# TensorE's instruction stream cut into aligned lines that end in hinted branches

## The chip, the cores and the metric

The kernel runs on one core of a Trainium2 chip. The metric is the device time of one execution in microseconds (us); the median of the runs shown is compared. TensorE (PE) does the matrix products, VectorE (DVE) and ScalarE (ACT) carry results out of PSUM, SyncE (SP) issues the DMAs.

## The reference

For each of 512 samples there is a feature matrix of 200 fields by 64. Each field has its own 64x64 weight. The weights turn the features into a second matrix, and the output is the product of the two, field against field (512 x 200 x 200, float32):

```
r_feature (512, 200, 64), weight (200, 64, 64)
bilinear = einsum('bie,ied->bid', feature, weight)
out      = einsum('bid,bjd->bij', bilinear, feature)
```

## The kernel before

The batch is cut into 4 groups of 128 samples; the two halves of a group sit on the upper and the lower 64 partitions. Fields 0 to 191 are cut into 3 chunks of 64, and the last 8 are the tail. Work comes in units, 252 of them, and each unit writes one of 4 pairs of PSUM banks in turn:

- `mix` (L197, 48 units of 32 products): 16 fields of a chunk times their weights, each a product of 64x64 with 64 columns. ACT and DVE copy the result into `mixed`.
- `score` (L228, 192 units of 8 products): for 4 samples of each half, the mixed chunk against all 200 fields, each 64x64 with 200 columns. A unit's 800 columns go to `tile` by one copy, by ACT or DVE in turn (L270).
- `tail_mix` (L215, 4 units of 16 products) and `tail` (L244, 8 units of 64 products): the same for the last 8 fields.

`walk` (L47) writes the order out by hand and is the same for every engine: the units of a chunk's scores, with the mixes of the next chunk put between them at fixed places. TensorE's program is this walk, fully unrolled: 3648 calls of `matmul`. Each becomes two LDWEIGHTS and two MATMULs, so that the trace has 7296 of each. Ahead of a unit TensorE waits for its banks to be copied out (`wait_banks`), sometimes for `mixed` or for a load.

Nothing in this program branches. An instruction is 64 bytes, and the program is read from memory while it runs. The trace shows that reading as packets of 16 KB, which is 256 instructions; the texts below call such a piece a line. SyncE sends 100 output transfers of 800 KB (they use 6 slots of `tile` in turn), and in between the loads of the next group's features: all of it shares the DMA engines with the reading of instructions.

Of the kernel before, what the change touches and what calls it, by code (L numbers as in the profile page):

```python
# [38 lines left out]
def half_rows(h):  # L39
    return slice(h * EMB, (h + 1) * EMB)  # L40


def next_chunk(g, c):
    return (g, c + 1) if c + 1 < CHUNKS else (g + 1, 0)


def walk(score, tail, mix, tail_mix):  # L47


    n = 0  # L50
    for m in range(MIX_UNITS):
        mix(n, 0, 0, m)
        n += 1
    for g in range(GROUPS):
        for c in range(CHUNKS):
            for t in range(TILES):
                for u in range(2):
                    score(n, g, c, t, u)
                    n += 1
                if c == 1 and t in TAIL_AFTER:  # L60
                    tail(n, g, TAIL_AFTER.index(t))
                    n += 1
                to, chunk = next_chunk(g, c)
                if t in MIX_AFTER and to < GROUPS:
                    mix(n, to, chunk, MIX_AFTER.index(t))
                    n += 1
                if c == 0 and t == TAIL_MIX_AFTER:
                    tail_mix(n, g)
                    n += 1
# [33 lines left out]
TILE_OF = {tile: k for k, tile in enumerate(OUT_TILES)}  # L103


def build(nc, x, weight, out, out_tail):
    sb = lambda name, shape: nc.alloc_sbuf_tensor(name, shape, F32)
    w_sb = sb("w_sb", [128, FIELDS, EMB])
# [16 lines left out]
    def load_part0(eng, g, n):  # L125
        size = QUADS // PART0_LOADS
        quads = slice(n * size, (n + 1) * size)
        eng.dma_start(x_sb[:, 2 * (g % 2), quads], x[g, 0, :, quads]).then_inc(part0_loaded[g % 2], 16)  # L128

    def load_part1(eng, g, p):  # L130
        quads = slice(p * PIECE_QUADS, (p + 1) * PIECE_QUADS)
        eng.dma_start(x_sb[:, 1, quads], x[g, 1, :, quads]).then_inc(part1_loaded[p], 16)

    with nc.Block() as block:

        @block.sync
        def _(sp):
            def load_w(n):
                a, b = W_PIECES[n]
                sp.dma_start(w_sb[:, a:b, :], weight[:, a:b, :]).then_inc(w_loaded[n], 16)  # L140

            for n in range(PART0_LOADS):
                load_part0(sp, 0, n)
            load_w(0)
            for p in range(PIECES):
                load_part1(sp, 0, p)
            load_w(1)
            load_w(2)
            for k, (kind, g, *rest) in enumerate(OUT_TILES):
                for e in range(2):  # L150
                    n = NUMBER[("tail", g, e) if kind == "tail" else ("score", g, *rest, e)]
                    sp.wait_ge(copied[e], COPIES[n][e])
                to = out_tail[g] if kind == "tail" else out[g, rest[0], rest[1]]
                sp.dma_start(to, tile[:, k % SLOTS]).then_inc(slot_out[k % SLOTS], 16)
                if kind == "score" and g + 1 < GROUPS:
                    c, t = rest
                    if c == 0 and t % 2 == 1:

                        load_part0(sp, g + 1, t // 2)
                    if c == CHUNKS - 1:  # L160

                        load_part1(sp, g + 1, t)
            for s in range(SLOTS):
                sp.wait_ge(slot_out[s], 16 * len(range(s, len(OUT_TILES), SLOTS)))
# [4 lines left out]

        @block.tensor  # L170
        def _(pe):
            def wait_banks(n):

                if n >= BANK_PAIRS:
                    old = n - BANK_PAIRS
                    for e in range(2):
                        if old == 0 or COPIES[old][e] > COPIES[old - 1][e]:
                            pe.wait_ge(copied[e], COPIES[old][e])

            def wait_copies(n):  # L180
                for e in range(2):
                    pe.wait_ge(copied[e], COPIES[n][e])

            def wait_part0(g):
                pe.wait_ge(part0_loaded[g % 2], 16 * PART0_LOADS * (g // 2 + 1))

            def wait_part1(g, p):
                pe.wait_ge(part1_loaded[p], 16 * (g + 1))

            def x_field(g, h, field):  # L190
                part = 1 if field >= PART else 2 * (g % 2)
                return x_sb[half_rows(h), part, :, field % PART, :]

            def x_sample(g, h, quad, pair):
                return x_sb[half_rows(h), g % 2:g % 2 + 2, quad, :, pair]

            def mix(n, g, c, m):  # L197
                wait_banks(n)
                wait_part0(g)
                pe.wait_ge(w_loaded[c], 16)  # L200
                first = c * CHUNK + m * MIX_FIELDS
                if first + MIX_FIELDS > PART:
                    for p in range(PIECES):
                        wait_part1(g, p)
                bank = n % BANK_PAIRS * 2
                for r in range(BANK_FIELDS):
                    for swap in range(2):
                        field = first + swap * BANK_FIELDS + r
                        for h in range(HALVES):
                            last = nc.tensor.matmul(  # L210
                                psum[half_rows(h ^ swap), bank + swap, r * HALF_SAMPLES:(r + 1) * HALF_SAMPLES],
                                w_sb[half_rows(h), field, :], x_field(g, h, field), start=True, stop=True)
                last.then_inc(unit_ready, 1)

            def tail_mix(n, g):  # L215
                wait_banks(n)
                pe.wait_ge(w_loaded[CHUNKS - 1], 16)
                for p in range(PIECES):
                    wait_part1(g, p)
                for r in range(TAIL):  # L220
                    for h in range(HALVES):
                        last = nc.tensor.matmul(  # L222
                            psum[half_rows(h), n % BANK_PAIRS * 2, r * HALF_SAMPLES:(r + 1) * HALF_SAMPLES],
                            w_sb[half_rows(h), TAIL_FIRST + r, :], x_field(g, h, TAIL_FIRST + r),
                            start=True, stop=True)
                last.then_inc(unit_ready, 1)

            def score(n, g, c, t, u):  # L228
                wait_banks(n)
                if t == 0 and u == 0:  # L230
                    wait_copies(NUMBER["mix", g, c, MIX_UNITS - 1])
                if c == 0 and u == 0:
                    wait_part1(g, t)
                for a in range(2):
                    quad = 4 * t + 2 * u + a
                    for pair in range(2):
                        for h in range(HALVES):
                            last = nc.tensor.matmul(  # L238
                                psum[half_rows(pair), n % BANK_PAIRS * 2 + h, a * FIELDS:(a + 1) * FIELDS],
                                mixed[half_rows(h), (CHUNKS * g + c) % 2, quad, :, pair],  # L240
                                x_sample(g, h, quad, pair), start=True, stop=True)
                last.then_inc(unit_ready, 1)

            def tail(n, g, e):  # L244
                wait_banks(n)
                if e == 0:
                    pe.wait_ge(zeroed, 1)
                    wait_copies(NUMBER["tail_mix", g])
                for piece in range(2):
                    for b in range(4):  # L250
                        for tile4 in range(4):
                            four = 8 * e + 4 * piece + tile4
                            for h in range(HALVES):
                                weights = tails[half_rows(h), four].rearrange("p b w -> p (b w)")
                                last = nc.tensor.matmul(  # L255
                                    psum[tile4 * TAIL_TILE:(tile4 + 1) * TAIL_TILE, n % BANK_PAIRS * 2 + h,
                                         piece * FIELDS:(piece + 1) * FIELDS],
                                    weights[:, b * TAIL_TILE:(b + 1) * TAIL_TILE],
                                    x_sample(g, h, 2 * four + b // 2, b % 2), start=b == 0, stop=b == 3)
                last.then_inc(unit_ready, 1)  # L260

            walk(score, tail, mix, tail_mix)

        def copies(eng, copy, engine):

# [77 lines left out]
```

## Time and profile before

| what | value |
|---|---|
| median of 3 runs | 347.33 us (344.71 to 351.31) |
| the profiled execution | 347.19 us |
| its span, first to last instruction | 345.4 us |
| PE busy | 250.5 us, 73% |
| DVE busy, ACT busy | 148.4 us, 128.3 us |
| DMA, mean | 335 GB/s |
| granted TensorE clock, mean | 0.930 |

The span leaves 1.8 us of the profiled execution outside. Busy time is an average over stages; "issue" in a row means that the engine waited for nothing that the profile shows (no semaphore, no transfer of the kernel). A DMA share above 1.00 comes from the overlap of packets on one engine and means that the engines are full.

### The profile page before, as it was taken

What the parts mean: (1) busy time and instruction counts of PE and PEld (TensorE: products, weight loads), DVE (VectorE), ACT (ScalarE), POOL (GpSimd) and SP (SyncE); (2) the same over time, 40 slices, a digit from 0 to 9 for tenths busy, and PEclk for the clock granted to TensorE, in tenths of its full rate; (3) what the DMA queues carried; (4) which work ended last, traced back from release to release, by engine and by line L of the source; (5) the groups of instructions that cost most, each with busy time, mean ns of one, the idle gap of its engine ahead of it and who ended that gap; (6) DMA issues with size and microseconds to landing.
All of it is one profiled execution on the core that took longest, in us unless ns stands there. A gap on an engine that the chain in (4) does not pass through costs nothing.

```text
span 345.4 us, 15674 instructions
## 1 busy us (share of the span) xinstructions
PE 250.5 (73%) x7296; PEld 221.2 (64%) x7296; DVE 148.4 (43%) x172; ACT 128.3 (37%) x177; POOL 2.4 (1%) x5
## 2 busy tenths in 40 slices
PE   0167679599967674969785967869985877987870
PEld 0156668378867573748775957748875766766760
DVE  0042455136634541605563553504653554635550
ACT  1032426045524422314452443403553444442540
POOL 2000000000000000000000000000000000000000
PEclk9987899899989988989998798989999999999995
DMA  7999998847999997757799999964899997746796
GB/s 302 423 426 423 400 368 280 331 193 289 351 409 399 395 388 261 236 242 291 300 374 418 395 366 421 306 286 194 335 373 390 407 386 312 289 199 260 284 408 286
DMA packets 21808, 115.70 MB, mean 335 GB/s; under 512 B 2416, under 2 KB 2416, under 8 KB 21360
## 3 DMA queue, kind: packets, MB, share of 16 engines
q1 hardware_dynamic: 21744, 114.70, 84.6%
q8 instruction: 58, 0.95, 1.1%
q14 instruction: 6, 0.05, 0.0%
HBM read 32.77 MB, written 81.92 MB: 332 GB/s over the span
## 4 chain that ended last, share of the span: by engine, by line
PE 72%; issue 19%; DMA 4%; DVE 1%; SPq 1%; ACT 1%
PE psum L238 46%; PE psum L210 16%; PE psum L255 9%; DMA w_sb<-w_dram 4%; PE psum L222 1%; DVE tile L270 1%; SPq L128 1%; ACT mixed L291 1%
## 5 line engine op out<-in xcount | busy, mean ns | idle before, releaser
L238 PE MATMUL psum<-x_sb,mixed 64*64 64x200 f32 x3072 | 173.2, 357 | 32.9 <-issue 29.5
L238 PEld LDWEIGHTS psum<-x_sb,mixed 64*64 64x64 f32 x3072 | 141.4, 143 | 49.5 <-issue 41.2
L270 DVE COPY tile<-psum 128x800 f32<-128x800 f32 x100 | 99.2, 992 | 141.2 <-PE psum L238 128.9
L270 ACT COPY tile<-psum 128x800 f32<-128x800 f32 x100 | 82.7, 827 | 117.2 <-PE psum L238 85.5
L210 PE MATMUL psum<-x_sb,w_sb 64*64 64x64 f32 x3072 | 67.7, 228 | 37.3 <-issue 21.3
L210 PEld LDWEIGHTS psum<-x_sb,w_sb 64*64 64x64 f32 x3072 | 65.6, 140 | 40.6 <-issue 39.5
L291 DVE COPY mixed<-psum 64x512 f32<-64x512 f32 x48 | 33.1, 689 | 28.2 <-PE psum L210 26.9
L291 ACT COPY mixed<-psum 64x512 f32<-64x512 f32 x48 | 27.9, 581 | 43.6 <-PE psum L210 43.0
L255 PE MATMUL psum<-x_sb,tails 64*32 64x200 f32 x1024 | 32.6, 377 | 13.0 <-issue 13.0
L255 PEld LDWEIGHTS psum<-x_sb,tails 64*32 64x32 f32 x1024 | 22.6, 115 | 21.7 <-issue 18.3
L293 ACT COPY mixed<-psum 128x512 f32<-128x512 f32 x24 | 14.1, 587 | 44.3 <-PE psum L210 44.2
L293 DVE COPY mixed<-psum 128x512 f32<-128x512 f32 x24 | 16.6, 692 | 17.6 <-PE psum L210 17.6
L222 PE MATMUL psum<-x_sb,w_sb 64*64 64x64 f32 x128 | 4.6, 220 | 0.5
L222 PEld LDWEIGHTS psum<-x_sb,w_sb 64*64 64x64 f32 x128 | 4.2, 132 | 0.9 <-issue 0.9
L300 ACT COPY tails<-psum 128x512 f32<-128x512 f32 x4 | 2.3, 586 | 0.3
L168 POOL MEMSET tails<- 128x2560 f32 x1 | 2.2, 2232 | 0.3 <-POOLq L324 0.3
L293 ACT ACT_TABLE_LOAD x1 | 1.3, 1283 | 0.7 <-PEq L324 0.7
L324 POOL MEMSET const-bfloat16-1.0<- 128x1 bf16 x1 | 0.1, 103 | 0.0
L324 POOL MEMSET const-uint8-127<- 128x1 uint8 x1 | 0.1, 102 | 0.0
L324 POOL MEMSET const-float32-0.0<- 128x1 f32 x1 | 0.1, 100 | 0.2 <-issue 0.2
L324 POOL MEMSET const-float32-1.0<- 128x1 f32 x1 | 0.1, 100 | 0.0
## 6 DMA issues: line engine op xcount, KB each, us to landing
out_dram<-tile SPq DMA_DIRECT2D x96, 800.0 KB, 6.3
x_sb<-x_dram SPq DMA_DIRECT2D x16, 800.0 KB, 8.7
x_sb<-x_dram SPq DMA_DIRECT2D x32, 400.0 KB, 7.7
w_sb<-w_dram SPq DMA_DIRECT2D x2, 2048.0 KB, 16.7
out_tail_dram<-tile SPq DMA_DIRECT2D x4, 800.0 KB, 4.5
w_sb<-w_dram SPq DMA_DIRECT2D x1, 2304.0 KB, 22.5
```

The lines of the kernel that those rows point to most:

```text
L128: eng.dma_start(x_sb[:, 2 * (g % 2), quads], x[g, 0, :, quads]).then_inc(part0_loaded[g % 2], 16)
L168: nc.gpsimd.memset(tails[:], 0.0).then_inc(zeroed, 1)
L210: last = nc.tensor.matmul(psum[half_rows(h ^ swap), bank + swap, r * HALF_SAMPLES:(r + 1) * HALF_SAMPLES], w_sb[half_rows(h), field, :], x ...
L222: last = nc.tensor.matmul(psum[half_rows(h), n % BANK_PAIRS * 2, r * HALF_SAMPLES:(r + 1) * HALF_SAMPLES], w_sb[half_rows(h), TAIL_FIRST + ...
L238: last = nc.tensor.matmul(psum[half_rows(pair), n % BANK_PAIRS * 2 + h, a * FIELDS:(a + 1) * FIELDS], mixed[half_rows(h), (CHUNKS * g + c) ...
L255: last = nc.tensor.matmul(psum[tile4 * TAIL_TILE:(tile4 + 1) * TAIL_TILE, n % BANK_PAIRS * 2 + h, piece * FIELDS:(piece + 1) * FIELDS], we ...
L270: copy(tile[:, k % SLOTS, engine], psum[:, bank:bank + 2, 0:2 * FIELDS]).then_inc(copied[engine], 1)
L291: copy(to[half_rows(h)], source[half_rows(1 - h)]).then_inc(copied[engine], 1)
L293: copy(to, source).then_inc(copied[engine], 1)
L300: copy(tails[:, :, :, 0:TAIL], source).then_inc(copied[engine], 1)
L324: nc = bacc.Bacc("TRN2", target_bir_lowering=False, num_devices=1)
```

## The change

TensorE's instructions are put into lines by hand. Every line begins at a multiple of 256 instructions (`addr_align`). Its first instruction is a hint that names a branch; the branch is the last instruction of the same line and goes to the start of the next. The helper counts 3 instructions for a unit's waits and 4 for a `matmul`, and ends a line when the next piece would take it past 244. The space between the branch and the next multiple of 256 isn't executed. The products, their order and their waits stay as they are, and so do the programs of the other engines.

```
+class Lines:
+    SIZE, MATMUL, WAITS, ROOM = 256, 4, 3, 244
+
+    def __init__(self, nc, pe):
+        self.nc, self.pe, self.count = nc, pe, 0
+        pe.br("pe_line0")
+        self.begin()
+
+    def begin(self):
+        name = f"pe_line{self.count}"
+        self.pe.addr_align(self.SIZE, 0, 0)
+        self.nc.switch_bb(name)
+        self.hint = self.pe.mark_branch_hint_location()
+        self.used = 1
+        self.count += 1
+
+    def take(self, size):
+        if self.used + size > self.ROOM:
+            self.pe.br(f"pe_line{self.count}").branch_hint(self.hint)
+            self.begin()
+        self.used += size
+
+    def end(self):
+        self.pe.br("pe_end").branch_hint(self.hint)
+        self.nc.switch_bb("pe_end")
...
         @block.tensor
         def _(pe):
+            lines = Lines(nc, pe)
...
             def score(n, g, c, t, u):
+                lines.take(lines.WAITS)
                 wait_banks(n)
...
                         for h in range(HALVES):
+                            lines.take(lines.MATMUL)
                             last = nc.tensor.matmul(
...
             walk(score, tail, mix, tail_mix)
+            lines.end()
```

`mix`, `tail_mix` and `tail` get the same two calls as `score`.

## Rows read from the trace of the kernel before

**Rows 1.** The page: the span, and the busy time of PE.

```profile
span 345.4 us, 15674 instructions
PE 250.5 (73%) x7296; PEld 221.2 (64%) x7296; DVE 148.4 (43%) x172; ACT 128.3 (37%) x177; POOL 2.4 (1%) x5
```

**Rows 2.** The chain that ended last: shares of the span by engine.

```profile
PE 72%; issue 19%; DMA 4%; DVE 1%; SPq 1%; ACT 1%
```

**Rows 3.** Waits of PE: us in total, times, longest.

```profile
PE psum L238 <- issue: 29.5, 17, 4.5
PE psum L210 <- issue: 21.3, 14, 3.1
PE psum L210 <- DMA w_sb<-w_dram: 16.0, 1, 16.0
PE psum L255 <- issue: 13.0, 6, 3.9
PE psum L238 <- ACT mixed L291: 3.4, 2, 2.0
```

**Rows 4.** DMA queues: packets, MB, share of 16 engines' span.

```profile
q1 hardware_dynamic: 21744, 114.70, 84.6%
q8 instruction: 58, 0.95, 1.1%
```

**Rows 5.** Stretches from one resumption to a later one (length, busy, clock, DMA share, GB/s).

```profile
254.49:260.78 6.29, 4.26 (x127) 3.84 (x127) 2.66 (x3) 2.82 (x4) 0.00 (x0) 1.00 1.02 415
260.78:267.07 6.29, 4.31 (x127) 3.85 (x127) 3.36 (x4) 2.24 (x3) 0.00 (x0) 1.00 1.02 385
267.07:272.80 5.73, 4.50 (x127) 3.81 (x126) 2.67 (x3) 2.81 (x4) 0.00 (x0) 1.00 1.02 403
272.80:278.61 5.81, 4.05 (x127) 3.68 (x127) 3.36 (x4) 2.24 (x3) 0.00 (x0) 1.00 1.03 412
245.00:250.00 5.00, 5.00 (x151) 4.39 (x154) 2.89 (x4) 2.82 (x4) 0.00 (x0) 1.00 0.76 299
292.98:302.10 9.12, 8.44 (x251) 7.03 (x252) 5.34 (x6) 3.90 (x5) 0.00 (x0) 1.00 0.68 271
```

**Rows 6.** Timeline of PE at the start (start, us, what, idle before).

```profile
15.99 5.43 PE L210 MATMUL psum<-x_sb,w_sb 64*64 64x64 f32 x221 [15.99 <-DMA w_sb<-w_dram]
23.82 1.33 PE L210 MATMUL psum<-x_sb,w_sb 64*64 64x64 f32 x35 [2.40 <-issue]
```

**Rows 7.** DMA queues of 0 to 20.4 us, then of 20.4 to 23.8 us.

```profile
q1 hardware_dynamic: 1483, 7.56, 91.6%
...
q1 hardware_dynamic: 407, 1.49, 108.6%
q8 instruction: 1, 0.02, 2.0%
```

**Rows 8.** DMA queues of 254.5 to 258.3 us, then of 258.3 to 259.3 us.

```profile
q1 hardware_dynamic: 400, 1.60, 103.7%
...
q1 hardware_dynamic: 77, 0.39, 97.2%
q8 instruction: 1, 0.02, 5.5%
```

**Rows 9.** DMA queues of 136.5 to 137.7 us, then of 137.7 to 138.9 us.

```profile
q1 hardware_dynamic: 12, 0.06, 11.6%
...
q8 instruction: 1, 0.02, 5.6%
```

**Rows 10.** Timeline of PE: the stop ahead of 136.51 us.

```profile
136.51 5.30 PE L238 MATMUL psum<-x_sb,mixed 64*64 64x200 f32 x80 [4.47 <-issue]
```

**Rows 11.** The chain in order of time, 255 to 261 us: start, us, what.

```profile
256.37 0.90 PE psum L210 x46
...
257.38 1.37 PE psum L238 x28
258.75 2.03 issue
```

More of the change, by code:

```diff
@@ L215, in tail_mix @@
             def tail_mix(n, g):
+                lines.take(lines.WAITS)
                 wait_banks(n)
@@ L221, in tail_mix @@
                     for h in range(HALVES):
+                        lines.take(lines.MATMUL)
                         last = nc.tensor.matmul(
@@ L228, in score @@
             def score(n, g, c, t, u):
+                lines.take(lines.WAITS)
                 wait_banks(n)
@@ L237, in score @@
                         for h in range(HALVES):
+                            lines.take(lines.MATMUL)
                             last = nc.tensor.matmul(
@@ L244, in tail @@
             def tail(n, g, e):
+                lines.take(lines.WAITS)
                 wait_banks(n)
@@ L254, in tail @@
                                 weights = tails[half_rows(h), four].rearrange("p b w -> p (b w)")
+                                lines.take(lines.MATMUL)
                                 last = nc.tensor.matmul(
```

## The prediction

> **What bounds the kernel now.** I read the chain of waits first. PE holds 72% of it and "issue" 19%; copies and output transfers hardly appear [rows 2]. So TensorE sets the end, by its work and by stops that no semaphore and no transfer of the kernel explains. The table of waits gives their size: 29.5 + 21.3 + 13.0 = 63.8 us in 37 stops, none longer than 4.5 us. Real waits are small beside it: 16.0 us for the first weights, 3.4 us for copies [rows 3].
>
> What is the engine waiting for? Count products between stops. In the stretch after 254.49 us TensorE stops and resumes every 127 MATMULs (a product that lies on an edge is counted on both sides), four times in a row [rows 5]. A MATMUL and its LDWEIGHTS are two instructions, so about 126 pairs and a few waits are 256 instructions, one line. The queue that carries "instruction" packets of 16 KB had 58 packets in the run [rows 4], and 58 x 256 = 14,848 just covers the 14,592 MATMULs and LDWEIGHTS [rows 1] and 256 more for waits and prologue. So the stops are waits for the next line.
>
> When does the fetch of a line begin? At the start TensorE did 221 MATMULs and then stood for 2.40 us [rows 6]. Up to 20.4 us no instruction packet moved, and then one did [rows 7]: two lines were there at launch, and the third was asked for only about when the second was entered. The stretches after 254.49 us say the same: no such packet in the first 3.8 us after the resumption, one in the next us, and the resumption at 260.78 [rows 5, 8]. With the DMA engines nearly idle it is shorter: TensorE resumed at 136.51, the engines were 12% busy, and the packet of the next line was moving between 137.7 and 138.9 [rows 9, 10]. In the 1.2 us before that packet it can't have gone through half a line, since 46 products took 0.90 us at the fastest pace of the kernel, 20 ns each [rows 11]. So the request goes out on entry to a line or within its first instructions, it is for the line directly behind, and what varies is how long it stands behind the bulk transfers. I call the time from the entry of one line until the next is usable L: 6.29, 6.29, 5.73 and 5.81 us, mean 6.0, where the DMA share is 1.02 [rows 5]. At a share of 0.68, 251 MATMULs (two lines) took 9.12 us with 8.44 busy, so L is at most about 4.6 there; at 0.76 five us passed with no stop [rows 5]. A line takes the larger of L and its own work, which is 4.05 to 4.50 us in those four stretches.
>
> [...]
>
> **The change, part by part.** *More lines.* The helper's own arithmetic over `walk`: a line holds 1 for the hint, 3 for each unit and 4 for each product up to 244. Going through the 252 units with it gives 64 lines of 57.0 products on average, 114 MATMULs. Now a line holds 3648 / 58 = 62.9, 126 MATMULs. With the prologue's line there will be 65 fetches in place of 58. That is the expensive part. Where lines are bound by L, each line costs L whatever is in it. About 37 of 57 boundaries have a stop [rows 3]; scaled to 64 lines that is 37 x 64 / 57 = 41.5, so 4.5 more bound lines at 6.0 us = +27 us, while the work of unbound lines is only cut differently. Some lines that just hid their fetch no longer do (their work falls from about 4.3 to 3.9 us): I leave them inside the range, up to +6.
>
> *Relief.* The bytes stay, so a longer run loads the DMA engines less. q1 and q8 fill 85.7% of the span [rows 4]; at +5% it is 81.6%. Between the share of 1.02 with L = 6.0 and 0.68 with L = 4.6 at most, L falls by 1.4 per 0.34, or 4.1 us per unit. So 0.041 x 4.1 = 0.17 us a line, times 64 = -11 us. This is the softest term; its ends are 0 and -16.
>
> *Hint and branch.* Two instructions more for each line, 128 in all. The trace has neither. The near row for a plain instruction is the 20 ns for two at the fastest pace, 10 ns each [rows 11], so at least 1.3 us in all if nothing hides them; the longest thing that a boundary does beside the packet is the 1.5 us between the packet (by 259.3) and the resumption at 260.78 [rows 5, 8]. A branch that went through that again in 41.5 lines would cost +62; boundaries without a stop pass unseen today, so nothing speaks for it, and I keep a fifth, 0.3 us, as the far end. While TensorE has instructions in its queue they are hidden; in a bound line the request has gone out already at the entry, and the hint lies beside the fetch. A pair is seen only where the fetch is late: I take 41.5 x about 0.04 = +2 us, with ends 0 and +12 (0.3 us in each bound line). [...]
>
> *What the hint can fetch.* It stands first in a line and names a branch whose target is the line directly behind, the very one that is fetched in sequence, and it is executed no sooner than the line is entered. By the rows the request goes out then anyway. So I cost its gain at nothing; this is the choice on which the sign hangs. [...]
>
> *Start.* TensorE's code begins on a fresh line. It has 114 to 118 MATMULs and the next as many, against 221 before the first stop now [rows 6]: some 10 products, 0.2 us. Nothing.
>
> Other engines keep their programs. ACT and DVE follow TensorE; a slower TensorE moves their waits, and output slots only get freer.
>
> Sum against the profiled execution: 347.2 + 27 - 11 + 2 = 365; this counts all bound lines at the L of the fullest stretches. The stops' mean is 63.8 / 37 = 1.7 us on a work of 4.3 [rows 3, 5], so a mean bound line is nearer 5.7, not 6.0: -1.4, and lines of slow products (the tail's, and those at the lower clock) gain nothing from being shorter: -2. I take 361 us. The profiled execution (347.19) is the median of the runs (347.33), so nothing is to be shifted. Own range: all terms at their kind ends 347 + 20 - 16 = 351, at their hard ends 347 + 33 + 12 - 8 = 384; the ends won't meet, so 351 to 377.
>
> **The rivals.**
> *A. The hint lets the fetch run further ahead* (two lines instead of one, or a request that overtakes). For it: the hint is an extra request, and the launch shows two lines resident, so a place for one exists beside the line in use. Against: the rows show the request already at the entry. Price: two lines of work, 8 us, cover the L of 6.0, so most of the 63.8 us go and a span of 282 us is left. But the transfers need 0.857 x 345.4 = 296 us of full engines [rows 1, 4], and they cannot be full in the first 3 us or at the end: 305 at the least. With fewer stops DMA is fuller and L longer, so 316 us, between 305 and 335.
>
> *B. It ends slower still: the same line is fetched twice.* Place: every entry, where the sequential request and the hint's go out together and stand one behind the other in the queue of instruction packets. An instruction packet took about 1 us (one of 16 engines for 5.5% of 1 us x 16 = 0.9 us) [rows 8]. In 41.5 bound lines that is +37 us on top of 361: 400 us. It decides once q8 shows about 130 packets. A branch that drops a fetch under way and starts it anew would cost a whole L per bound line, 200 us and more; I give this little.
>
> *C. The change doesn't do what it says:* branch or hint is dropped in building, or has no effect, and only the aligned lines remain. That is the forecast less the hint and branch: 359.
>
> **How the numbers follow.** Forecast 0.53, A 0.28, B 0.11, C 0.08. A measurement of this kernel tells about 2% from no change (340.4 to 354.3 us). The forecast and C put about a fifth of their mass below 354, A almost none above 340: faster 0.28, same 0.13, slower 0.59. The likeliest case's own range is 351 to 377. The range for the whole leaves out most of B above and the best of A below: 311 to 380 us.
>
> **What the profile would show.** Right: 64 to 66 packets on q8; stops every 114 MATMULs or so, 40 or more of them; "issue" at 75 to 90 us in the waits; in full stretches the same 5.7 to 6.3 us from one resumption to the next with fewer MATMULs in it; the DMA mean at about 322 GB/s. A: "issue" under 30 us, an instruction packet before the first line is used up, DMA share near 1.00 in most stretches, and waits for output slots on ACT and DVE. B: some 130 packets. C: 65 packets and the same pace. The prediction is wrong if the request of a line in sequence goes out later than its entry in most lines, or if the hint can ask for a line that the sequence would not have asked for yet.

## The result and the profile after

The changed kernel takes 415.53 us (median of 4 runs, 412.03 to 421.39) against 347.79 us: 1.195 times as long, 95% interval 1.177 to 1.213. The forecast was 361 us, with a range of 311 to 380. Some executions of a kernel here are slower for no reason in its code (hint_mid below ran in 366.76 to 377.70 us); the times are medians of all runs, the ratios and their intervals come from the undisturbed runs alone.

The page of the changed kernel, with its chain (shares of the span by engine) and its instruction queue:

```profile
span 410.2 us, 15802 instructions
PE 278.8 (68%) x7296; PEld 245.5 (60%) x7296; DVE 148.8 (36%) x172; ACT 128.1 (31%) x177; POOL 2.4 (1%) x5
...
q8 instruction: 59, 0.97, 1.0%
...
PE 68%; issue 26%; DMA 3%; ACT 0%; SPq 0%; DVE 0%
```

Its waits of PE, and one line of the view by source for the branches and one for the hints (TensorE's sequencer; shortest, median and longest in ns):

```profile
PE psum L245 <- issue: 46.9, 20, 5.9
PE psum L277 <- issue: 38.3, 18, 5.7
PE psum L296 <- issue: 18.6, 8, 4.5
PE psum L259 <- issue: 1.1, 2, 0.9
...
L128 PEldq COMPARE_BRANCH  x63: 176/181/1916, 18.6 to 397.1; - x63
L121 PEldq BRANCH_PREFETCH_HINT  x64: 31/31/50, 0.8 to 397.4; - x64
```

Three things stand out. The program has 128 instructions more than before (15,802 against 15,674), 64 hints and 64 branches, but 59 packets of instructions and not 65: *the lines are still full*. And the stops came to 104.9 us in 48 places (46.9 + 38.3 + 18.6 + 1.1) where 63.8 in 37 stood in [rows 3]. That is 41.1 of the 64.8 us by which the span grew. Most of the rest is PE's own busy time, 278.8 us in place of 250.5 for the same products, with the mean granted clock at 0.865 in place of 0.930. What takes the place of [rows 5] are these stretches between two resumptions (length, busy, clock, DMA share, GB/s):

```profile
137.66:147.43 9.77, 6.40 (x125) 5.38 (x126) 1.98 (x2) 1.65 (x2) 0.00 (x0) 0.67 0.73 268
147.43:157.48 10.05, 6.49 (x123) 6.35 (x124) 2.67 (x3) 2.81 (x4) 0.00 (x0) 0.67 0.67 246
```

A stop still comes after 123 to 125 MATMULs, where the change's arithmetic has 114. So, against what "The change" says, the alignment did not take effect, and the distance between stops shows that no space was left. In the code it stands behind the branch that ends its block; slot255 below, with the alignment ahead of the branch, has 64 packets and takes 359.9 us. The stretches from hint to branch (57 products x 4, the pair itself and a few waits, some 234 instructions by estimate) slide over lines of 256, and the branch falls on another slot in each line. A line now takes 10 us, about 6.4 of them busy at a granted clock of 0.67, and the DMA share is 0.7, where before the stretches of 6 us had 1.02: the fetch isn't slower for want of DMA engines.

In the first of these stretches the branch (view by source, with its time) and the packets of the DMA queues, of 137.7 to 142.9, 143.0 to 144.7 and 144.7 to 147.4 us, are:

```profile
L128 PEldq COMPARE_BRANCH  x1: 181/181/181, 143.0 to 143.0; - x1
...
q1 hardware_dynamic: 213, 1.16, 53.8%
...
q1 hardware_dynamic: 111, 0.61, 90.6%
...
q1 hardware_dynamic: 124, 0.79, 95.9%
q8 instruction: 1, 0.02, 2.7%
```

TensorE resumed at 137.66 and no instruction packet moved for 7 us. It came after the branch at 143.0. In the kernel before the packet moved within 3.8 to 4.8 us with the engines full [rows 8], and within 1.2 to 2.4 us with them nearly idle [rows 9, 10]. That gives the theories. (A hint is called armed from its own execution until that of the branch that it names.) **H**, a hint that is armed when a line is entered holds back the fetch of the next one until its branch; **B**, taken branches themselves do; **S**, hints and branches cost only their own time (64 x 0.21 us = 14 us by the medians of the two rows above, of 68).

### The profile page after: what moved, and what is told of

It reads as the page before. It is cut to its first block, busy times and chain, and to the rows that moved or that the text cites. A ratio compares the mean times of both kernels' runs of the same rounds, so it can differ in the third digit from the quotient of the medians.

```text
span 410.2 us, 15802 instructions
## 1 busy us (share of the span) xinstructions
PE 278.8 (68%) x7296; PEld 245.5 (60%) x7296; DVE 148.8 (36%) x172; ACT 128.1 (31%) x177; POOL 2.4 (1%) x5
## 3 DMA queue, kind: packets, MB, share of 16 engines
q1 hardware_dynamic: 21744, 114.70, 72.9%
## 4 chain that ended last, share of the span: by engine, by line
PE 68%; issue 26%; DMA 3%; ACT 0%; SPq 0%; DVE 0%
PE psum L277 43%; PE psum L245 16%; PE psum L296 8%; DMA w_sb<-w_dram 3%; PE psum L259 2%; SPq L159 0%; ACT mixed L333 0%; DVE tile L312 0%; ACT tile L312 0%; DVE mixed L333 0%
## 5 line engine op out<-in xcount | busy, mean ns | idle before, releaser
L277 PE MATMUL psum<-x_sb,mixed 64*64 64x200 f32 x3072 | 189.6, 384 | 40.1 <-issue 38.3
L277 PEld LDWEIGHTS psum<-x_sb,mixed 64*64 64x64 f32 x3072 | 152.9, 154 | 58.9 <-issue 49.2
L245 PE MATMUL psum<-x_sb,w_sb 64*64 64x64 f32 x3072 | 77.3, 241 | 62.9 <-issue 46.9
L245 PEld LDWEIGHTS psum<-x_sb,w_sb 64*64 64x64 f32 x3072 | 75.1, 153 | 67.7 <-issue 65.5
L333 DVE COPY mixed<-psum 64x512 f32<-64x512 f32 x48 | 33.1, 689 | 41.1 <-PE psum L245 39.8
L296 PE MATMUL psum<-x_sb,tails 64*32 64x200 f32 x1024 | 33.4, 375 | 18.6 <-issue 18.6
L259 PE MATMUL psum<-x_sb,w_sb 64*64 64x64 f32 x128 | 7.2, 284 | 1.2 <-issue 1.1
L259 PEld LDWEIGHTS psum<-x_sb,w_sb 64*64 64x64 f32 x128 | 6.7, 196 | 1.5 <-issue 1.5
```

What stands on the lines that cost most here:

```text
L245: last = nc.tensor.matmul(psum[half_rows(h ^ swap), bank + swap, r * HALF_SAMPLES:(r + 1) * HALF_SAMPLES], w_sb[half_rows(h), field, :], x ...
L259: last = nc.tensor.matmul(psum[half_rows(h), n % BANK_PAIRS * 2, r * HALF_SAMPLES:(r + 1) * HALF_SAMPLES], w_sb[half_rows(h), TAIL_FIRST + ...
L277: last = nc.tensor.matmul(psum[half_rows(pair), n % BANK_PAIRS * 2 + h, a * FIELDS:(a + 1) * FIELDS], mixed[half_rows(h), (CHUNKS * g + c) ...
L296: last = nc.tensor.matmul(psum[tile4 * TAIL_TILE:(tile4 + 1) * TAIL_TILE, n % BANK_PAIRS * 2 + h, piece * FIELDS:(piece + 1) * FIELDS], we ...
L333: copy(to[half_rows(h)], source[half_rows(1 - h)]).then_inc(copied[engine], 1)
```

## The experiments

All ratios are against the kernel before on the same chip, with 95% intervals.

**Branches without hints** (branch_only).

```
-        self.hint = self.pe.mark_branch_hint_location()
...
-            self.pe.br(f"pe_line{self.count}").branch_hint(self.hint)
+            self.pe.br(f"pe_line{self.count}")
```

> The change with its 64 branches and without its 64 hints. Theory H (an armed hint holds back the fetch of the next line until its branch is executed): the fetch goes out on entry again, so the time is that of the kernel before plus at most 64 x 0.2 us of branches, 347 to 358 us, stops at every 256 instructions, 'issue' near 64 us. Theory B (it is the taken branches that delay the fetch): 405 to 420 us, as with the hints. Theory S (hint and branch only cost their own time on TensorE's queue, 0.18 us and 0.03 us): about 358 us here and everywhere, which the changed kernel's 415 already speaks against.

348.25 us, 1.012 (1.004 to 1.020). But its page has 15677 instructions, three more than before: all but three of the branches, which lead to what comes next, were dropped along with their hints. It shows that the 68 us need the hints or the branches, not which.

**Hints next to their branches** (hint_late).

```
-        self.hint = self.pe.mark_branch_hint_location()      # in begin()
...
+            hint = self.pe.mark_branch_hint_location()       # in take()
-            self.pe.br(f"pe_line{self.count}").branch_hint(self.hint)
+            self.pe.br(f"pe_line{self.count}").branch_hint(hint)
```

> The same 64 hints and branches as the change, but each hint stands directly ahead of its branch instead of at the start of the stretch, so it is armed for less than 0.1 us and almost never across the border of a line. Theory H: 348 to 360 us, like the branches alone. Theory B: 405 to 420 us. Theory N (any hint, wherever it stands, spoils the fetch, for instance by replacing the sequential request with one of its own target): 405 us or more.

355.35 us, against 346.21 for the kernel before on that chip. All 64 hints and 64 branches are there (15802 instructions). Its four runs lie between 349.49 and 356.73 us, so the price of the pairs is 3 to 11 us, and no interval can be given. So B falls, and N with it: the same instructions cost that little when a hint is armed for a moment, and 68 us when it is armed across the border of a line. The small price is below the 14 us of their own time. The packets say the same: of the 59 of the changed kernel, 58 began 1.1 us or more after the start of the latest hinted branch (the other one 0.6 us); of the 59 of hint_late, 13 began sooner than that.

**What the change describes, made true** (slot255). The alignment goes ahead of the branch, where it takes effect (64 packets in place of 59):

```
-        self.pe.addr_align(self.SIZE, 0, 0)          # in begin()
...
+            self.pe.addr_align(self.SIZE, 255, 0)    # in take(), ahead of br
             self.pe.br(f"pe_line{self.count}").branch_hint(self.hint)
```

> What the change describes, made true: an alignment ahead of each branch puts it into slot 255 and its target and the hint into slot 0, so that there are 64 lines of up to 244 and a hint is armed for a whole line but never at the entry of one. 65 to 66 instruction packets. Theory H with the decision taken at the entry: the request is out before the hint, so the time is that of more lines only, 350 to 375 us. Theory H with the hold at any time: every request waits for the end of its line, so each line costs its work of 4 us plus a fetch of 4 to 6: 64 x 9 = 580 us. If the hint's own fetch runs ahead: under 340 us.

359.9 us, 1.034 (1.024 to 1.045), 64 packets. The hint in slot 0 is executed after the entry and doesn't hold the fetch back: 580 us were expected for that. slot16_nohint below, with as many lines and no hints, is 6 us faster.

**The slot of the branch as a dose** (slot16, slot128, slot224). Only the number in `addr_align` changes; the hint stands right behind each branch, so one is armed at every entry. The space that the alignment jumps over now lies ahead of the branch, so less than the slot's number is executed with the hint armed: up to some 110 instructions in slot128 and 200 in slot224 (an estimate from the 240 that a stretch holds; the line of slot224 shown below has 101 MATMULs and 101 weight loads), and in slot16 next to nothing.

> The same 64 lines with each branch in slot 16 and its hint in slot 17: a hint is armed at the entry of every line, but resolved after 16 instructions (about 0.3 us). Theory H: fetch held by about 0.3 us, so 355 to 380 us, little above the same lines without hints. Theory B: the branch comes early in every line, so no more than that either. A time above 400 would speak for theory N. It is the low end of a row in which only the slot of the branch changes.

> As slot16, but each hinted branch in slot 128 and the hint behind it in slot 129: a hint is armed at the entry of every line and stays so for half of it. Theory H (armed at the entry, the request waits for the branch): half a line's work, about 2 us, comes on top of slot16 in each bound line, so 386 + 64 x 1.5 to 2.0 = 480 to 515 us at most, and above 430 in any case; packets follow a hinted branch. Theory N (any armed hint costs the same): 386 us as slot16.

> Hinted branch in slot 224, hint in slot 225. Theory H: the request waits for 7/8 of the line, about 3.5 us, so above slot128 by some 1 to 1.5 us a line: 520 to 600 us, nearly every line bound. Theory N: 386 us. If the hold also ends when TensorE has run dry, the rise is smaller but still there.

| branch in slot | hints | time, us | ratio |
|---|---|---|---|
| none; the jump ends in slot 16 | none | 353.75 | 1.022 (1.000 to 1.044) |
| none; the jump ends in slot 255 | none | 376.15 | 1.092 (1.068 to 1.116) |
| 16 | yes | 386.48 | 1.122 (1.114 to 1.130) |
| 128 | yes | 426.89 | 1.243 (1.227 to 1.260) |
| 224 | yes | 587.58 | 1.694 (1.663 to 1.725) |
| 255 | yes | 359.9 | 1.034 (1.024 to 1.045) |

The products, the waits and the packets (63 or 64) are the same in all rows. What isn't the same is how a line is entered. These are the jumps over the space by source, of slot16, slot16_nohint, slot128, slot224 and slot255_nohint, and last the hinted branch of slot255:

```profile
L128 PEldq COMPARE_BRANCH  x63: 180/536/4920, 19.8 to 380.0; - x63
...
L127 PEldq COMPARE_BRANCH  x63: 280/1407/5207, 20.0 to 336.6; - x63
...
L128 PEldq COMPARE_BRANCH  x63: 180/188/195, 18.6 to 409.9; - x63
...
L128 PEldq COMPARE_BRANCH  x63: 180/180/195, 18.5 to 574.4; - x63
...
L127 PEldq COMPARE_BRANCH  x63: 168/170/176, 18.8 to 353.7; - x63
...
L129 PEldq COMPARE_BRANCH  x63: 290/1312/4147, 18.9 to 344.5; - x63
```

In all these traces a jump inside a line takes 168 to 215 ns (the 215 is slot255's own jump over the space), one into the next line at least 280. So in slot16_nohint and slot255 every line is entered by a jump; in slot128, slot224 and slot255_nohint TensorE runs on into every line; in slot16 35 lines of 63 are jumped into and 28 run into.

slot16 came out above its 355 to 380, and slot128 below its 430. The steps are unequal: the stops (the sums of PE's waits for "issue") are 95.4, 114.1 and 225.2 us in the three traces, and PE's busy time is 269.9, 281.7 and 337.7 us, at mean granted clocks of 0.883, 0.893 and 0.786. One reading, not tested, is that a short hold makes lines wait that just hid their fetch, and a long one pays in full. The waits of slot224, and the timeline of PE in it:

```profile
PE psum L246 <- issue: 102.2, 31, 5.2
PE psum L278 <- issue: 91.1, 26, 5.7
PE psum L297 <- issue: 27.3, 9, 5.2
PE psum L260 <- issue: 4.6, 2, 4.4
...
123.95 1.24 PE L246 MATMUL psum<-x_sb,w_sb 64*64 64x64 f32 x36 [5.07 <-issue]
...
132.32 0.80 PE L246 MATMUL psum<-x_sb,w_sb 64*64 64x64 f32 x18 [3.60 <-issue]
```

Between these two resumptions lie the hinted branch (view by source) and three stretches, the last two split at that branch and at the packet (the DMA share is the last number but one), with the DMA queues of the last:

```profile
L129 PEldq COMPARE_BRANCH  x1: 176/176/176, 127.9 to 127.9; - x1
...
123.95:127.94 3.99, 3.99 (x101) 3.99 (x101) 1.62 (x3) 1.41 (x2) 0.00 (x0) 0.61 0.01 5
127.94:129.40 1.46, 0.62 (x24) 0.34 (x16) 0.75 (x1) 0.00 (x0) 0.00 (x0) 1.00 0.00 0
129.40:132.32 2.92, 0.00 (x0) 0.00 (x0) 0.00 (x0) 0.00 (x0) 0.00 (x0) 0.69 0.71 280
...
q8 instruction: 1, 0.02, 3.2%
```

This is the mechanism without any cover: for 4 us TensorE works and the DMA engines are empty (share 0.01), yet nothing is fetched. At 127.94 the branch is executed, 1.5 us later the packet moves, and 2.9 us after that TensorE resumes. Taken over the 62 resumptions of slot224 from stops of over 0.4 us, the next packet came at least 4.64 us later; over those of the other traces, in slot128 at least 2.34 us (53), in slot16 at least 0.90 (42), in the kernel before 1.11 (38). And behind the first hinted branch of each of the three traces no packet (62, 63 and 63) began sooner than 1.15 us after the start of the latest such branch.

**The layouts without hints** (slot16_nohint, slot255_nohint).

> The layout of slot16 (64 lines, a jump over the space between two of them) with no hint. It separates the lines from the hints. Theory H: 350 to 362 us, so that 25 to 35 us of slot16 are the hints'. If it is the jumps into the next line that cost, it stays near 386 us.

> The layout of slot255 with no hint: 64 lines in place of 58 and a jump over the space, nothing else. Theory H: 352 to 362 us, at most 8 below slot255 (the hinted branch's 0.2 us). It is the price of more and shorter lines alone, which the forecast put at +16 us (27 less 11).

353.75 us (above) and 376.15 us, 1.092 (1.068 to 1.116). The first leaves 33 us of slot16 to its hints, their branches and the 28 lines that are run into. The second is a miss: slower than the same lines with hints (359.9). It is the one to compare slot128 and slot224 with, as its lines are run into like theirs: 51 and 211 us are left to the hinted branches. The two layouts differ in how a line is entered. In slot16_nohint a jump leads over the space into the next line; in slot255_nohint it leads to slot 255 of the same line, and from there TensorE runs on.

**A hint whose target is the next line** (hint_mid). In the change and in the slots 16 to 224 the target of the branch lies in the branch's own line. Here it lies in the next; the alignment to slot 255 is that of slot255:

```
+            if self.count % 2 == 1 and self.hint:
+                branch.branch_hint(self.hint)
+                self.hint = None
...
+        if self.count % 2 == 0 and self.used >= 128 and self.hint is None:
+            self.hint = self.pe.mark_branch_hint_location()
```

> The lines of slot255, but a hint stands in the middle of every second line and names the branch in slot 255 of the line behind it, whose target is slot 0 of the next: armed at the entry of every second line, and its target is the very line that runs next in sequence. In the changed kernel and in slot16, 128 and 224 the target lay in the branch's own line. Theory H-hold (while a hint is armed at the entry no request goes out until its branch): 32 lines pay their whole work and a fetch, 32 x (4 + 5.3) + 32 x 5.5 = 475 us or more, packets of those lines only after their branch. Theory H-target (the hint redirects the request to the line of its target, and nothing is fetched only because that line is already there): the target is the next line, so 355 to 372 us, as slot255 and slot255_nohint.

368.98 us, 1.058 (1.048 to 1.069): H-target. One line of it: the hint in the line before (L134), the resumption, the hinted branch (L128), and the DMA queues of 204.3 to 206.6 us:

```profile
L134 PEldq BRANCH_PREFETCH_HINT  x1: 36/36/36, 198.7 to 198.7; - x1
...
202.71 3.38 PE L285 MATMUL psum<-x_sb,mixed 64*64 64x200 f32 x67 [1.85 <-issue]
...
L128 PEldq COMPARE_BRANCH  x1: 391/391/391, 206.7 to 206.7; - x1
...
q1 hardware_dynamic: 119, 0.64, 69.9%
q8 instruction: 1, 0.02, 2.8%
```

The hint was armed from 198.7 to 206.7, over the entry, and the packet moved ahead of the branch. Of 31 such lines 22 have the packet ahead of the branch, and in 7 of the other 9 it began 0.1 to 0.9 us after the branch's start, sooner than any of slot16, slot128 and slot224. So an armed hint doesn't hold the fetch as such. What the runs show is that the packet waits for the branch where the target is in the line in use, and doesn't where it is in the next. The reading is that the hint turns the request to the line of its target, so that nothing is left to fetch while that is the line in use. A hint to a line farther off, which would bring in that line out of turn, wasn't run, so the turning itself is inferred.

**Full lines entered by a jump, and by running on** (jumps, nops). slot255_nohint pointed to a gain. `jumps` has no hints and no blocks, only an alignment at 58 places, listed by the number of the product. With a third argument of 0 `addr_align` jumps over the space, without it the space is filled with no-ops (NOP, 13 ns each in the trace of nops):

```
+JUMPS = {63, 126, 188, 250, 311, 372, 433, 496, ...}
+class Stream:
+    def __init__(self, pe):
+        self.pe, self.products = pe, 0
+        pe.addr_align(256, 0, 0)
+    def product(self):                     # ahead of each matmul
+        if self.products in JUMPS:
+            self.pe.addr_align(256, 0, 0)  # nops: addr_align(256, 0)
+        self.products += 1
```

> No hints and no blocks: only an alignment at 58 chosen places of TensorE's program, so that lines are as full as before (about 254 of 256, 59 lines) and end in a jump to slot 0 of the next one. In the earlier runs the next packet came at least 0.55 to 0.65 us after a resumption where lines were entered by a jump (slot255, slot16_nohint), and at least 1.03 to 1.13 us where they were entered by running on (before, branches alone, slot255_nohint). Theory J (entering by a jump sends the request about 0.4 us sooner): about 38 bound lines x 0.4 = -15 us, 328 to 338 us. Theory L (only the number and filling of the lines counts, and slot255_nohint was slow because of its short jump ahead of the border): 345 to 352 us.

> The same 58 places as jumps, but the 0 to 5 free slots at the end of a line are filled with no-ops, so that TensorE runs on into the next line and makes no jump. Theory J (the jump is what gains): 344 to 352 us, like the kernel before, and no packet sooner than 1.0 us after a resumption. Theory L (the alignment or the fresh first line gains): 330 to 338 us, like jumps.

`jumps` takes 333.93 us, 0.951 (0.943 to 0.958), the fastest here. `nops`, with the same lines and places, takes 357.73 us, 1.033 (1.027 to 1.039). So it is the jump that gains: 24 us between the two medians, 29 by the ratios, as they ran on different chips. nops missed its range of 344 to 352 too: it is slower than the kernel before. The view by source of each (L121 in both), then the waits of jumps:

```profile
L121 PEldq COMPARE_BRANCH  x58: 280/1497/4627, 20.5 to 316.7; - x58
```

```profile
L121 PEldq NOP  x166: 13/13/13, 18.8 to 348.9; - x166
```

```profile
PE psum L232 <- issue: 26.8, 17, 3.0
PE psum L262 <- issue: 20.7, 12, 2.7
PE psum L280 <- issue: 6.7, 3, 3.8
PE psum L245 <- issue: 3.8, 2, 2.4
```

The no-ops' own time is 2 us of the loss at most (166 x 13 ns by the row above). Where the rest of the 10 us that nops loses against the kernel before comes from (one line more, other products at the borders) no run here separates. The jump takes a median of 1497 ns, and the trace of jumps shows what TensorE's sequencer waits for in it: 48 of the 58 jumps took more than 0.4 us, and each of these ended 1.31 to 1.51 us after the end of the instruction packet of the same number (jump 2 goes with packet 2, and so on). 58.0 us of stops are left (the sum of the four rows of jumps) against 79.2 in nops (38.7 + 23.4 + 13.1 + 4.0), and PE's busy time is 244.1 us against 256.5, at mean granted clocks of 0.955 and 0.922. Line by line in the two traces, after a stop the next packet comes as late in both (mean 3.15 us after the resumption in jumps, 3.10 in nops); where a border was passed without a stop, it comes 1.94 us after the border's first product in jumps (24 lines) and 2.88 in nops (20). No packet of jumps came more than 4.5 us after the entry; in nops the latest came 6.2 after. Theory J's own reason, 0.4 us in the bound lines, is therefore not what the traces show; that the packet comes sooner where TensorE still has work queued is. These are not the same lines in both; over all 58 borders the mean is 2.6 us after the first product in jumps and 3.0 in nops. Why is open. (The traced execution of nops took 366.33 us, above its median, so its stops are somewhat too high.)

**The best form with hints** (full_hinted): 60 full lines, built like slot255.

> What the change might have been: 60 full lines, a hint in slot 0 that names the branch in slot 255 to the next line. A hint is never armed at an entry, the lines are entered by a jump as in jumps. If a harmless hint adds only the branch's 0.2 us and one more line: 336 to 344 us. If the hint really brings the next line in sooner than the entry does, below 330 us.

340.84 us, 0.984 (0.977 to 0.990): a little faster than before, 7 us slower than the same kind of lines with bare jumps (11 by the ratios). The hint brings nothing that the jump doesn't.

## Why the prediction was wrong

*What bounds the kernel* held: the stops are instruction fetches (a stop ends about 1.4 us after a packet in 11 of the 14 traces), one line ahead, asked for at the entry (in jumps no packet came more than 4.5 us after it). Each experiment that moved the request moved the time.

*More lines* failed at its base. "64 lines of 57.0 products" was read from the helper and not from what is built; 59 packets say that the lines weren't there. Rival C allowed for a part of the change that has no effect, but took what is left for harmless.

*The sum was right for the program as described.* slot255 is that program, and took 359.9 us where the forecast had 361. That the two meet is partly luck. Its terms are less good: the lines alone cost 353.75 - 333.93 = 20 us when entered by a jump (64 against 59 lines) and 376.15 - 357.73 = 18 when run into, where I had 27 - 11 = 16 for six more than before. One step of the sum is also wrong in itself: a stop of 1.7 us on a work of 4.3 is 6.0 us and not "nearer 5.7", so the 1.4 us taken off for it had no ground. What I costed at nothing, how a line is entered, is worth 22 to 24 us between those pairs; in slot255 the jump's gain hides a part of the lines' price.

*"So I cost its gain at nothing; this is the choice on which the sign hangs"* is the step that failed. I bounded the hint by the work it could save and by its own time (0 to +12 us) and gave it no way to put off the request that goes out in sequence. The runs show that it does: while a hint with its target in the line in use is armed, the packet of the next line doesn't come (in slot16, slot128 and slot224 none began sooner than 1.15 us after the start of the latest hinted branch, behind the first of them). As built, the target is in that line and the branch on any slot. The price runs from at most 33 us (slot16, 386.48 - 353.75, entries by running on included) over 51 (slot128, 426.89 - 376.15) to 211 (slot224, 587.58 - 376.15), and the change, over whose lines the slot wanders, pays 68 us, between the first and the last. Nor did the sum have a term for a change of the clock: 28.3 us of the longer span are PE's busy time, at 0.865 of the full clock in place of 0.930. Rival B named a loss on the same wire, but by a doubled fetch, 130 packets and 400 us; the packets were 59.

*Relief* had the right sign: at 415 us the engines are at 73.9% (72.9 + 1.0), but no fetch gets sooner by it that isn't asked for.

*Hint and branch*: 3 to 11 us for 64 pairs (hint_late), inside the bounds of 0 and +12, above my +2. A hinted branch of the changed kernel takes 181 ns in the median and 176 at least and a hint 31, 0.21 us for a pair. My term had about 0.04 in each bound line, an estimate that no run shows.

The branches that put off a fetch here were the hinted ones with a target in their own line (587.58 us in slot224 against 376.15 in slot255_nohint); jumps into the next line at the border made the kernel 5% faster (jumps, 0.951).

## What to carry to other kernels

Where TensorE stops at even distances (some 126 MATMULs here, which with their weight loads and waits are 256 instructions) for no reason that the profile names, look for the packets of its instruction queue: when each moves after the line before was entered says whether the fetch is slow or was asked for late. Don't let a branch hint be armed at the border of a line when its target is in the line in use then (slot224, 587.58 us); a short, unhinted jump from a full line to the start of the next was better than any hint here (jumps 333.93 us, full_hinted 340.84). Before costing a layout, count in the built program what the layout was to bring (packets, distance between stops), since the alignment behind the branch did nothing here (59 packets where the prediction counted 65).

## What the hardware showed that was not expected

- A branch prefetch hint with its target in the line in use puts off the fetch of the next line until its branch: in the line of slot224 (587.58 us) that is shown, 4.0 us of TensorE's work (123.95 to 127.94 us) at a DMA share of 0.01 with nothing fetched.
- A jump into the next line made the kernel 24 us faster than running into it (333.93 against 357.73 us), although each takes at least 0.28 us of the sequencer.
- From an instruction packet's end to the resumption about 1.4 us pass (median over the stops in 11 of the 14 traces here; 1.6 in slot255 and full_hinted, 1.8 in slot16).
